# Second convolution of four graphs in one 512-column product instead of two pairs, with inputs, norm constants and engine orders rearranged

**Trace summary.** One profiled execution on the slowest core, in us unless ns is written; L12 is line 12 of the kernel. 1 busy time (PEld: TensorE's weight loads), 2 busy tenths in 40 slices (PEclk: granted clock), 3 DMA queues, 4 the chain that ended last, 5 costly groups with the idle time before them and its releaser, 6 DMA issues.

```text
span 73.1 us, 1642 instructions; the slowest of 8 cores (72.3 to 73.1 us)
## 1 busy us (share of the span) xinstructions
PE 64.9 (89%) x468; PEld 60.3 (82%) x468; DVE 58.6 (80%) x217; ACT 45.1 (62%) x130; POOL 17.2 (23%) x58
## 2 busy tenths in 40 slices
PE   1996498999989999999999999999999999889800
PEld 1994287999879999999999999999999889658600
DVE  0163779989999999959294999897989899999950
ACT  0600399535889948256508353269839899999920
POOL 5995100192730000000000600401122643300000
PEclk9999999999999999999999999999999999999999
DMA  0998999898100000000000000000000000000223
GB/s 7 260 157 268 287 333 317 283 336 266 50 4 0 0 0 4 0 9 0 0 0 0 0 0 9 0 0 0 0 0 4 0 0 9 0 0 0 88 85 114
DMA packets 2888, 5.29 MB, mean 72 GB/s; under 512 B 320, under 2 KB 1728, under 8 KB 2880
## 3 DMA queue, kind: packets, MB, share of 16 engines
q1 hardware_dynamic: 2592, 4.99, 23.2%
q10 hardware_dynamic: 288, 0.20, 0.9%
HBM read 4.66 MB, written 0.52 MB: 71 GB/s over the span
## 4 chain that ended last, share of the span: by engine, by line
PE 68%; DVE 10%; DMA 7%; issue 5%; ACT 3%; POOL 1%; ACTq 1%; DVEq 1%; POOLq 0%
PE bank L1097 24%; DMA smalls<-small_dram 7%; PE bank L1041 6%; PE bank L1039 6%; PE bank L1040 6%; PE bank L1237 5%; PE bank L1090 5%; PE bank L1233 2%; PE bank L1082 2%; POOL rstd L384 1%; PE bank L1050 1%; PE bank L1056 1%; DVE msg L303 1%; DVE xn L868 1%; DVE edge L849 1%
## 5 line engine op out<-in xcount | busy, mean ns | idle before, releaser
L389 POOL TENSOR_TENSOR var<-mv,eps 128x2 f32<-128x2 f32 x4 | 0.9, 218 | 27.2 <-DVE mv L816 27.2
L1045 PE MATMUL bank<-ident 128*128 128x128 f32 x26 | 4.8, 367 | 1.5 <-POOL ident L423 1.5
L1045 PEld LDWEIGHTS bank<-ident 128*128 128x128 f32 x26 | 4.6, 279 | 1.5 <-POOL ident L423 1.5
L1258 PE MATMUL bank<-r_t,raw 128*128 128x128 f32 x32 | 5.3, 292 | 0.3 <-ACT raw L218 0.3
L1097 PE MATMUL bank<-cv_hi,c_wl 128*128 128x256 f32 x34 | 5.4, 289 | 0.0
L1097 PE MATMUL bank<-cv_hi,c_wh 128*128 128x256 f32 x34 | 5.3, 285 | 0.0
L395 POOL TENSOR_TENSOR imag<-mag,half 128x2 f32<-128x2 f32 x4 | 3.1, 775 | 8.9 <-ACT adjT L530 8.9
L1097 PE MATMUL bank<-cv_lo,c_wh 128*128 128x256 f32 x34 | 5.1, 288 | 0.0
L1258 PEld LDWEIGHTS bank<-r_t,raw 128*128 128x128 f32 x32 | 4.1, 190 | 1.1 <-ACT raw L218 0.9
L221 ACT ACTIVATE hT<-bank 128x256 f32<-128x256 f32 x4 | 1.5, 385 | 5.6 <-PE bank L1050 5.5
L1097 PEld LDWEIGHTS bank<-cv_hi,c_wl 128*128 128x128 f32 x34 | 4.6, 189 | 0.1
(11 more groups left out here) (180 smaller groups left out, 230.5 us busy)
## 6 DMA issues: line engine op xcount, KB each, us to landing
adjT<-adj_t_dram SPq DMA_DIRECT2D x2, 512.0 KB, 9.2
adj_in<-adj_dram SPq DMA_DIRECT2D x2, 512.0 KB, 11.9
raw<-w_taps_dram SPq DMA_DIRECT2D x3, 256.0 KB, 6.6
g_w<-w_gates_dram SPq DMA_DIRECT2D x1, 576.0 KB, 9.9
out_dram<-msg SPq DMA_DIRECT2D x4, 128.0 KB, 2.0
x_in<-x_dram SPq DMA_DIRECT2D x3, 128.0 KB, 6.8
raw<-w_taps_dram SPq DMA_DIRECT2D x1, 320.0 KB, 6.0
mids<-mid_dram SPq DMA_DIRECT2D x1, 196.0 KB, 4.6
```

What stands on the lines that cost most here:

```text
L1045: pe.matmul(bank[:, n, 0:P], ident[:, :], ident[:, :], start=True, stop=True)
L1258: last = pe.matmul(bank[:, BANK_PV[NT * b + t], 0:D], probT[b][:, m, t * P:(t + 1) * P], h2b[b][:, m, :], start=(m == 0), stop=(m == NT - 1))
```

**Starting point.**

| quantity | value |
|---|---|
| time, median of 3 runs | 74.87 us (74.78 to 76.64) |
| span of the profiled execution on its slowest core | 73.1 us (cores: 72.3 to 73.1) |
| instructions | 1642 |
| TensorE matmul busy | 64.9 us, 89% |
| VectorE busy | 58.6 us, 80% |
| ScalarE busy | 45.1 us, 62% |
| GpSimd busy | 17.2 us, 23% |
| mean granted TensorE clock | 1.000 on this core, 0.986 to 1.000 on the others |
| chain that ended last: TensorE, VectorE, DMA | 68%, 10%, 7% |

**Reference program.**

```python
h = relu(layernorm(x))                                # x: 32 graphs, 256 nodes, 128 features
xc = transpose(h, (0, 2, 1))
c = relu(bn1(conv1d(xc, conv1_w, pad=0)))             # kernel size 1
c = bn2(conv1d(c, conv2_w, pad=8))                    # kernel size 17, 128 -> 128 channels
x_conv = transpose(relu(c + xc), (0, 2, 1))
s = h @ w_se.T + b_se
A = exp(-pairwise_square_distance(s)) * adj
x_nmp = A @ relu(h @ w_msg.T + b_msg)
gi = concatenate([x_conv, x_nmp], -1) @ w_ih.T + b_ih # gates r, z, n
gh = h @ w_hh.T + b_hh
r, z = sigmoid(gi_r + gh_r), sigmoid(gi_z + gh_z)
x = x + (1 - z) * tanh(gi_n + r * gh_n) + z * h

h = relu(layernorm(x))
Xp = h @ W_a
A = Xp @ Xp.T;  mag = norm(A, axis=2);  A = A / (mag * mag.T)
att = softmax(where(adj > 0, leaky(A, -0.2), -9e15))
out = x + elu(att @ h + bias)
```

**Modification.** The buffers of the two pairs are merged, so that each of the 78 products of the second convolution covers all four graphs in 512 columns; the sums for the even and the odd columns go to two banks. The inputs of graphs 2 and 3 are one transfer, third on ScalarE's queue, ahead of most of the other loads; their layer norm's power is one instruction. The batch norms' power is an instruction by itself. The hidden part of the third gate has a bank of its own, and the last of the partial products ends each gate's sum whichever it is. The assignment of banks, and the order of the calls on TensorE, VectorE, ScalarE and GpSimd, are new.

```diff
-            sp.dma_start(x_in[0][:, :, :], x[0]).then_inc(x_loaded[0], 16)
+            sp.dma_start(x_in[0], x0).then_inc(x_loaded[0], 16)
             sp.dma_start(mids[:, :], mid).then_inc(mid_loaded, 16)
...
-            load_x(2)
-            load_x(3)
...
-            act.dma_start(x_in[1][:, :, :], x[1]).then_inc(x_loaded[1], 16)
+            act.dma_start(x_in[1], x1_in).then_inc(x_loaded[1], 16)
             act.dma_start(smalls[:, :], small).then_inc(small_loaded, 16)
+            act.dma_start(x_all[:, 2:4, :, :], x23).then_inc(x_loaded[2], 16)
...
+            def rstd1_(n):
+                of = slice(X_GROUPS[n][0], X_GROUPS[n][-1] + 1)
+                pool.wait_ge(mv1_done, X_GROUPS[n][-1] + 1)
...
+                pool.tensor_tensor(rstd1[:, of, :], var1[:, of, :], half[:, of, :], ALU.pow).then_inc(rstd1_done, 1)
+
+            def norm_power():
+                pool.wait_ge(bn_step, 1)
+                pool.wait_ge(half_made, 1)
+                pool.tensor_tensor(bn_r[:, :], bn_v[:, :], half[:, 0, :], ALU.pow).then_inc(bn_step, 1)
...
+            dist_constants()
+            identity()
+            late_constants()
+            conv_pads()
             rstd1_(0)
             rstd1_(1)
+            gate_consts()
             rstd1_(2)
-            gate_consts()
-            rstd1_(3)
-            late_constants()
+            norm_power()
+            dist_pads()
...
-            def conv2_common(k, part, term):
-                pe.wait_ge(c1_hi_done, G * (k + 1))
+            def conv2_common(part, term, first=False, last=False):
+                pe.wait_ge(sums_split[part], SUMS_LO if term == LH else SUMS_HI)
+                pe.wait_ge(c1_hi_done, B_CORE)
...
+                mm = terms(ps(BANK_COMMON), c2_sh, c2_sl, cv_hi[:, 0], cv_lo[:, 0], term,
+                           [(m, m) for m in range(*SUM_PARTS[part])], first, last)
...
+                mm = terms(ps(BANK_CONV2), c2_wh, c2_wl, cv_hi[:, 1], cv_lo[:, 1], term,
...
+                mm = terms(ps(BANK_CONV2 + 1), c2_wh, c2_wl, cv_hi[:, 2], cv_lo[:, 2], term,
...
             def gate_hn(b):
-                gate_h(b, ps_cols(BANK_ZI[b]), 2, True, True).then_inc(hn_mm, 1)
+                gate_h(b, ps_cols(BANK_HN[b]), 2, True).then_inc(hn_mm, 1)
...
             pe.wait_ge(ident_made, 1)
-            warm(13, 0)
+            warm(12, 0)
             hT_(0)
-            pe.wait_ge(hT_done[0], 1)
+            conv1(0)
             hT_(1)
-            conv1(0)
-            conv1(1)
             messages(0)
             messages(1)
-            conv2_common(0, 0, HH)
-            conv2_common(0, 0, HL)
...
+            hT_(2)
+            hT_(3)
+            conv1(1)
+            conv1(2)
+            conv1(3)
+            messages(2)
+            pe.wait_ge(msg_done[0], 1)
+            messages(3)
+            conv2_common(0, LH, first=True)
+            conv2_common(1, HH)
...
+            conv2_odd(1, LH, last=True)
+            conv2_even(1, HL, last=True)
+            gate_z_h(0)
+            pe.wait_ge(n_lo_done, 1)
+            lrT_(1)
+            gate_z_n(0)
+            gate_r_h(0)
+            gate_in_n(0)
+            gate_z_c(0)
+            gate_in_c(0, last=True)
+            pe.wait_ge(lrT_done, 2)
+            nmp(1)
...
```

More of the change, by code:

```diff
@@ L33 @@
 SLOPE = -0.2
-NORMS_WITH = 1
 MASKED = 3.0e38
@@ L42, with build @@
 W_MSG, W_A, W_BIAS, NMID = 0, SE_EVEN, SE_EVEN + D, 2 * SE_EVEN + D
[L45 to L64, removed]
+BANK_HT = (0, 1, 3, 4)
+BANK_CONV1 = (0, 5, 3, 4)
+BANK_MSG = (2, 1, 6, 2)
+BANK_SIDES = (1, 1)
+BANK_DIST = (1, 1, 4, 3)
+BANK_NMP = (1, 1, 5, 6)
+BANK_COMMON = 7
+BANK_CONV2 = 3
+BANK_HN = (3, 7, 0, 4)
+BANK_R = (5, 6, 6, 7)
+BANK_ZI = (7, 0, 1, 0)
+BANK_GRU = (4, 2, 4, 5)
+BANK_H2T = (2, 2, 6, 7)
+BANK_XP = (5, 2, 6, 4)
+BANK_SCORE = (5, 6, 2, 0, 6, 7, 5, 7)
+BANK_IMAG = (4, 4, 0, 6)
+BANK_RROW = (0, 0, 0, 5)
+BANK_PROB = (5, 0, 2, 6, 0, 2, 6, 5)
+BANK_PV = (1, 2, 5, 1, 0, 2, 6, 5)
+def build(nc, x0, x1_in, x23, adj, adj_t, small, mid, att_in, w_taps0, w_taps1, w_taps2, w_taps3, w_gates, out):
     fp32 = mybir.dt.float32
@@ L97, in build @@
         g_wh, g_wl = (sb(n, [P, 3, 3 * D], f32r) for n in ("g_wh", "g_wl"))
-        half, eps = sb("half", [P, NT + 2]), sb("eps", [P, NT])
-        bn_s, bn_m, bn_b = (sb(n, [P, 2]) for n in ("bn_s", "bn_m", "bn_b"))
+        half, eps = sb("half", [P, B_CORE, NT]), sb("eps", [P, B_CORE, NT])
+        bn_v, bn_r, bn_s, bn_m, bn_b = (sb(n, [P, 2]) for n in ("bn_v", "bn_r", "bn_s", "bn_m", "bn_b"))
         gate_b, gate_t = sb("gate_b", [P, 2]), sb("gate_t", [P, 2])
@@ L108, in build @@
         g_w = sb("g_w", [P, 3, 3 * D])
-        x_in = each("x_in", [P, NT, D])
+        x_all = sb("x_in", [P, B_CORE, NT, D])
+        x_in = [x_all[:, b, :, :] for b in range(B_CORE)]
         adj_in, adjT = two("adj_in", [P, T, N]), two("adjT", [P, T, N])
-        stat1, mv1 = each("stat1", [P, NT, 6]), each("mv1", [P, NT, 2])
-        var1, rstd1 = each("var1", [P, NT + 2]), each("rstd1", [P, NT + 2])
+        stat1, mv1 = each("stat1", [P, NT, 6]), sb("mv1", [P, B_CORE, NT, 2])
+        var1, rstd1 = sb("var1", [P, B_CORE, NT]), sb("rstd1", [P, B_CORE, NT])
         xn1, hT = each("xn1", [P, NT, D]), each("hT", [P, N])
         h_hi, h_lo = each("h_hi", [P, N], f32r), each("h_lo", [P, N], f32r)
[L117 to L120, removed]
+        common, hb = sb("common", [P, B_CORE, H]), each("hb", [P, N])
+        c1 = sb("c1", [P, B_CORE, 1 + N + 1])
+        c1_diff = sb("c1_d", [P, 2, B_CORE, H + 1])
+        cv_hi, cv_lo = (sb(n, [P, 3, B_CORE, REACH + H + REACH], f32r) for n in ("cv_hi", "cv_lo"))
         emb, emb_sq, emb_q = two("emb", [P, T, S]), two("emb_sq", [P, T, S]), two("emb_q", [P, T, 1])
@@ L226, in h_cols, with pair @@
             positive(eng, hT[b][:, :], ps_cols(BANK_HT[b])).then_inc(hT_done[b], 1)
+        def pair(k):
+            return slice(G * k, G * (k + 1))
         def c1_lo(eng, k):
+            eng.wait_ge(c1_hi_done, G * (k + 1))
             eng.wait_ge(c1_done, G * (k + 1))
-            eng.wait_ge(c1_hi_done, G * (k + 1))
-            eng.tensor_tensor(cv_lo[k][:, 0, :, REACH:REACH + H], c1[k][:, :, 1:1 + N:2],
-                              cv_hi[k][:, 0, :, REACH:REACH + H].bitcast(fp32), ALU.subtract).then_inc(c1_lo_done[k], 1)
+            eng.tensor_tensor(cv_lo[:, 0, pair(k), REACH:REACH + H], c1[:, pair(k), 1:1 + N:2],
+                              cv_hi[:, 0, pair(k), REACH:REACH + H].bitcast(fp32), ALU.subtract).then_inc(c1_lo_done[k], 1)
         def c1_d(eng, k):
@@ L243, in d_hi, with hb_sum, n_rounded @@
             eng.wait_ge(pads_made, 1)
-            rounded(eng, cv_hi[k][:, 1:3, :, REACH:REACH + H + 1], c1_diff[k][:, :, :, :]).then_inc(d_split[k], 1)
+            rounded(eng, cv_hi[:, 1:3, pair(k), REACH:REACH + H + 1], c1_diff[:, :, pair(k), :]).then_inc(d_split[k], 1)
         def d_lo(eng, k):
             eng.wait_ge(d_split[k], D_HI)
-            eng.tensor_tensor(cv_lo[k][:, 1:3, :, REACH:REACH + H + 1], c1_diff[k][:, :, :, :],
-                              cv_hi[k][:, 1:3, :, REACH:REACH + H + 1].bitcast(fp32),
+            eng.tensor_tensor(cv_lo[:, 1:3, pair(k), REACH:REACH + H + 1], c1_diff[:, :, pair(k), :],
+                              cv_hi[:, 1:3, pair(k), REACH:REACH + H + 1].bitcast(fp32),
                               ALU.subtract).then_inc(d_split[k], 1)
[L252 to L257, removed]
+        def hb_sum(eng, b):
+            eng.wait_ge(common_done, 1)
+            eng.tensor_tensor(by_parity(hb[b][:, :]), by_parity(hT[b][:, :]),
+                              common[:, b, :].unsqueeze(2).broadcast_to([P, H, 2]), ALU.add).then_inc(hb_done, 1)
+        def n_rounded(eng, b):
+            eng.wait_ge(nmp_mm, b + 1)
+            rounded(eng, n_hi[b][:, :], ps_cols(BANK_NMP[b])).then_inc(n_hi_done[b], 1)
         def messages_out(eng, b):
@@ L369, in _ @@
                 store(b)
-            for b in range(B_CORE):
-                sp.wait_ge(stored[b], 16)
+            sp.wait_ge(stored, 16 * B_CORE)
         @block.gpsimd
         def _(pool):
-            def rstd1_(b):
-                pool.wait_ge(mv1_done, b + 1)
+            def rstd1_(n):
+                of = slice(X_GROUPS[n][0], X_GROUPS[n][-1] + 1)
+                pool.wait_ge(mv1_done, X_GROUPS[n][-1] + 1)
                 pool.wait_ge(eps_made, 1)
-                pool.tensor_tensor(var1[b][:, 0:NT], mv1[b][:, :, 1], eps[:, :], ALU.add).then_inc(var1_done, 1)
-                pool.wait_ge(var1_done, b + 1)
+                pool.tensor_tensor(var1[:, of, :], mv1[:, of, :, 1], eps[:, of, :], ALU.add).then_inc(var1_done, 1)
+                pool.wait_ge(var1_done, n + 1)
@@ L414, in late_constants, with identity @@
                 last.then_inc(late_consts, 1)
-            def dist_pads(k):
-                for side in (dl[k], dr[k]):
+            def identity():
+                pool.memset(ident[:, :], 0.0).then_inc(ident_zero, 1)
```

(305 more changed lines are left out.)

515 lines of the change are left out of this document (188 added, 327 removed).

**Predicted.** The prediction took TensorE's stream to bound the kernel from 8 to about 58 us, with VectorE nearly as busy. Taking 1.0 to 1.8 us off, less some tenths for new waits, 74.9 less 1.5 gave 73.4 us, range 71.6 to 75.4.

**After the run.** Change in run time: +7.1%.

The changed kernel took 80.31 us (median of 4 runs, 79.74 to 80.86) against 74.97 us for the kernel before in the same comparison: 1.071 times the time, 95% interval 1.066 to 1.076. The span of the profiled execution grew from 73.1 to 78.3 us. The forecast was 73.4 us, faster.

The account below looks back on a forecast made before the run.

Parts of the forecast that it names:

- A start of the convolution near 13.3 us: Second convolution, begun at 11.0 us before, waits for loading, norms and powers of two more graphs; estimated start near 13.3 us.
- The late start costs nothing net: Before the second convolution, some 2.6 us of TensorE work of graphs 2 and 3 fills the wait; may give back 0.3 us.
- The sum: Whole kernel: 1.0 to 1.8 us off TensorE's stream, some tenths lost to new waits; 74.9 less 1.5 gives 73.4 us.
- 1.0 to 1.5 us from products of 512 columns: Second convolution: 156 narrow products take 18.7 us, 78 wide ones at most 17.7, or 17.2 at 0.22 us each.
- the tenths that it named for new waits: On TensorE's stream: new waits on VectorE for split operands take some tenths of a us from the saving.
- The strongest case for a slower kernel: VectorE delivers four graphs' operands late; TensorE idles 3 us between 9 and 20 us, again at first gates; 76.5 us; slower 0.18.

**Why the prediction was wrong.**

The main cause of the measured slowdown, 80.31 us where 73.4 were forecast, is the late arrival of the inputs of graphs 2 and 3 at a convolution that now waits for all four graphs. With that one transfer moved to second on SyncE's queue, ahead of the taps, the kernel took 75.21 us instead of 80.31, no longer distinguishable from the 74.98 us of the kernel before (ratio 1.003, interval 1.000 to 1.007). As written, the transfer stood third on ScalarE's queue while the taps streamed in on the other; its data were used from 8.3 to 10.1 us on, and the convolution began at 16.3 to 19.7 us instead of 11.0.

On the slowest core the 19.7 us add up, from the starts on single cores of several kernels: 9.5 until VectorE used the inputs, 6.5 from there to the first product where nothing disturbs (with the clearing moved ahead, at full clock), 1.5 for GpSimd's clearing in VectorE's way, and 2.2 for the halved clock. Behind its start the kernel had 58.6 to 59.0 us to go on every core, counted from the convolution's first product to the last instruction, whatever the start was.

Point by point:

- *A start of the convolution near 13.3 us.* This step failed: the start was 16.3 to 19.7 us. It named the loading, the norms and a second power on GpSimd, but put no arrival time on the transfer. The trace had 3.73 us of VectorE waiting for it. The number was near that of another kernel: with the transfer and the clearing both moved ahead the start was 13.5 to 13.7 us.
- *The late start costs nothing net, since work moved ahead fills it.* The moved work did come ahead, and the time from the convolution's start to the end fell from 62.1 to 58.7 us, by 3.4 us. But that pays for a start near 14.4 us, not for one at 19.7; the difference is the 5.2 us by which the span of the slowest core grew, from 73.1 to 78.3.
- *Nothing on the clock.* The sum took full clock throughout, as the page before had it. TensorE stood idle for 1.4 to 3.3 us behind graph 0's transpose and first convolution, and afterwards the granted clock was 0.50, 1.2 GHz, for some 3 to 7 us on seven of the eight cores; the eighth kept 1.00 through an idle gap of 2.48 us. With filler products in the gaps it stayed at 1.00 up to the convolution on all eight and the kernel took 78.59 us, 1.7 less. The Trainium skill, "TensorE: Matmul & The Clock Gate", section "What's actually happening", has the clock gate fall to half rate behind idle time and come back behind sustained work; the traces of these seven cores agree, with 1.00 before the gap and 0.50 in or behind it. They also show that where the low stretch falls decides its price. From 10.0 to 13.4 us it left a core with 8.0 us from its inputs to the start, the same as the core at full clock; from 12.7 to 19.6 it made 10.2 of them.
- *Nothing for GpSimd's clearing.* The sum counted on GpSimd only the powers. The clearing of the distance operands, 2.0 us, had been done before the first norm and came to lie on the normalizing of graphs 2 and 3, where VectorE's four instructions took 2.64 us instead of 1.12. With the clearing alone put back the kernel took 78.71 us. The Trainium skill, "SBUF — State Buffer", section "SBUF: two separate sides", says that VectorE and GpSimd share a pair of ports under an exclusive lock. One instruction that took 2.06 us, under 2.0 us of clearing, fits that, while the same clearing beside VectorE's statistics (0.45 us for two, with it as without) delayed nothing. That the clearing is the cause is shown by moving it; that the ports are the way it acts is not shown.
- *1.0 to 1.5 us from products of 512 columns in place of twice as many of 256.* This term was mis-sized. 512 columns took 0.237 us where 256 took 0.120; I had taken 0.22 from an fp32 product of 256 columns, another kind of operand. Two kernels that differ in the width alone, at a steady clock, gave 0.4 to 0.5 us in the convolution and 74.41 against 74.56 us in all. The sum then took off 1.5 us, above the middle of its own 1.0 to 1.8 even before the tenths that it named for new waits.
- *The strongest case for a slower kernel was VectorE too full, TensorE idle for 3 us before the convolution, and 76.5 us.* The idle time came, near the size named there (2.98 us in one gap on the slowest core), but the full VectorE was not its cause, since VectorE itself stood waiting; once the inputs came early it kept up, and TensorE did not stand still once in the convolution. What that case left out were the halved clock and the clearing; the kernel took 1.7 us less with the clock held up by fillers and 1.6 less with the clearing put back.

The parts overlap: 5.1 us for the transfer alone, 1.7 for the fillers, 1.6 for the clearing alone. They don't add, because early inputs also take away the idle time that halves the clock. With the transfer and the clearing both moved ahead the kernel took 74.41 us, 0.992 (0.989 to 0.994) of the kernel before. Of the 3.4 us saved behind the start, 2.6 go into a start at 13.6 instead of 11.0. Not tried alone were the new orders behind the convolution: if some 2.6 us of the 3.4 are the transposes, first convolutions and messages that merely moved ahead of the start (an estimate), and 0.4 the width, about 0.4 is left for them, by subtraction only.

**What to carry to other kernels.**

Before two halves of the work are merged into one wide step, write down when the last input of the late half lands, behind everything that shares the DMA engines with it; the merged step can't start sooner. Here it started 5.3 to 8.7 us later than before, and 5.1 us of the kernel's time came back with one transfer moved. Put in front of a long step, an idle gap of a few microseconds can cost twice: once by itself, and again at half clock in the work that follows. Here the second cost was 0 to 2.2 us, by where the low stretch fell. And compare cores: the time from the start of the long step to the end was 58.7 us on eight cores with starts from 16.3 to 19.7 us, and this alone finds the guilty stretch without one experiment.

**What the runs showed of the hardware that was not expected.**

- The transfer of 128 KB that was first on ScalarE's queue landed in 2.7 us, and the one of 256 KB that was third on it, issued at 1.66 us, took 7.8 on the traced core; second on SyncE's queue it took 5.0 to 5.6.
- Of two cores on which TensorE idled for the same 2.48 us, one kept the full clock up to the convolution and the other had it halved from 10.5 to 17.3 us; a third, with a gap of only 1.49 us, had it halved for 3.4 us.
- VectorE's normalizing instruction waits for GpSimd's clearing (0.34 us alone, 2.06 at worst under four clearing instructions in a row), its statistics instruction doesn't (0.28 us with and without).
